# A decoder layer on eight cores: tokens loaded and turned first, keys in one block, then chunk 0, then regrouping and the query bias

## The chip, the cores and the metric

The kernel runs on the 8 cores of one Trainium2 chip. Each core works on two of the 16 sequences and none sends anything to another. The metric is the device time of the slowest core in microseconds (us), as a median over runs.

Each core has five engines, each with its own list of instructions: TensorE (PE) for matrix products, VectorE (DVE), ScalarE (ACT) and GpSimd (POOL) for elementwise work, SyncE (SP) for issuing loads. They wait for each other by semaphores only. POOL issues DMAs too, among them those that add what they load to what lies in memory.

## The reference, cut to what matters

x and the context ctx are 16 sequences of 256 tokens with 512 columns. Three blocks follow each other, each behind a layer norm:

```python
xn = layernorm(x)
# 1: time-mixed attention, 1024 channels
K, V, R = (time_interp(xn, eps_m) @ W_m.T + b_m for m in "kvr")
e  = exp(clip(-relu(decay) * (T - 1 - t) + K));  eu = exp(clip(U + K))
A  = shift(cumsum(e * V)) + eu * V;  B = shift(cumsum(e)) + eu
x  = x + (sigmoid(R) * A / B) @ Wo.T + bo
# 2: cross attention to ctx
Q  = layernorm(x) @ Wq.T + bq;  Kc = ctx @ Wk.T + bk;  Vc = ctx @ Wv.T + bv
x  = x + softmax((Q @ Kc.T + side) / sqrt(32)) @ Vc @ Wo.T + bo
# 3: a feed-forward block with a token shift, a squared relu and a sigmoid gate
```

time_interp adds two neighbouring tokens: eps times the token before and (1 - eps) times the token after the one in question.

## The kernel before, in words

**Products in three parts.** Every product of two float32 matrices is formed from high and low parts in a rounded type: `three` (line 393) issues high x high, high x low and low x high, each 128x128 against 128x512. So each operand needs a *split*: ACT copies it into the rounded type (`high`, L680), and DVE (`rest`, L968) or POOL (`rest`, L1351) subtracts that from the raw value. For large weights ACT writes the negative instead (L699), and a DMA from POOL adds the weight to it: `kvr_add` (L1360), `o_add` (L1366).

**The order of PE's work** is written out by hand (lines 625 to 671): 7 warm-up products; `keys` for the first three quarters of the contraction; `turn1`, 16 transposes of the normalised tokens with the identity `ident`; the fourth quarter of the keys; `regroup` (keys times query weights, four groups of 12 products); then eight chunks of 128 channels, each with `project` for k, v and r (12 products each) and, from chunk 2 on, `output` of the chunk two before. Behind chunk 1's projections stands `query_bias` (12 products). Then come the values, scores and the feed-forward block, which the change leaves alone.

**Banks.** Groups of products take four PSUM banks in turn, in the order of their number n. `bank_left` makes a group wait until the group four before has been read. The other four banks, `acc`, hold the turned tokens until all mixes are formed, and later the attention's sums.

**The head on the other engines.** SP issues all loads in one list (lines 319 to 346): context and key weights by quarters of the contraction (the first key weight in two halves), two quarters of them, then a third, then the tokens `x_sb` in two loads (L305), the fourth quarter, four small tables (L330), query weights, chunk 0's weights, the side scores, two more tables (trem, mask), and weights of chunk 1. Chunks 2 and 3 wait for the last mix rest.

DVE measures the tokens (`statistics`, `aggregate`), POOL forms the reciprocal deviation (`rstd_of`), DVE and ACT normalise half each. After `turn1` ACT copies the turned tokens into `xtp` (`xt_leave`, L691), a tile with a margin of one column on either side. `mix(n)` (lines 992 to 1006) forms one of 12 time-mixed quarters (three matrices k, v, r, four quarters each) in one of four buffers of `mixtmp`: a copy of the last column (L1003, from SBUF), then one operation on 510 columns (L1004) that reads `acc` and `xtp`. ACT splits each (`mix_split`), DVE subtracts for odd n, POOL for even n (`mix_rest`); a buffer is taken again four mixes later. Between the mixes stand the splits and rests of keys (`key_split` L726, `key_remainder` L971), of g, the regrouped keys (`g_split`, `g_remainder`), of the query weights (ACT and POOL), and of the first weights (`first_split`, `first_weight_rest`).

**The chunks.** For chunk c ACT forms two exponentials of k (`exp_u` L742, `exp_e` L747), one of r (`exp_r` L754) and a reciprocal, and in between splits the weights of later chunks, in the order of the table `PARTS`. DVE's `chunk(c)` (lines 1075 to 1114) has two scans of 128x514 with `mask` (L1082, L1100) and some ten shorter operations. Before chunk 0 it forms four column tables (nbr, buk, negw, bvm, lines 1258 to 1261). In chunk 0 it also forms the low part of the query bias, in chunk 1 it adds the bias to the side scores (`bias_side`, L1033).

## Time and profile before

| | us |
|---|---|
| median of 3 runs | 226.88 (226.15 to 229.15) |
| profiled execution, device time | 225.41 |
| its span, core 3, the slowest | 223.6 |
| spans of all cores | 218.4 to 223.6 |
| PE busy, share of the span | 200.3, 90% |
| DVE busy | 174.6, 78% |
| ACT busy | 138.0, 62% |
| POOL busy | 61.4, 27% |

The profile is one execution. Times in it are microseconds from the first instruction of the core's span, and rows are of core 3 unless another is named. A product's record shows its latency; how fast products follow each other is seen from the distance of their starts.

### The profile page before, as it was taken

The page shows a single profiled execution, that of the slowest core. Times are in us where ns is not written, and L with a number is a line of the kernel's source. Part 1 is how long each engine was busy: PE and PEld are TensorE (multiplying, and loading weights), DVE is VectorE, ACT ScalarE, POOL GpSimd, SP SyncE. Part 2 cuts the span into 40 slices and gives each one's busy share as a digit, 9 for nine tenths or more (in the row PEclk, how much of TensorE's full clock was granted, in tenths as well). Part 3 has the DMA queues.
Part 4 walks back from the last instruction along what each step waited for, and adds up shares of the span by engine and source line. Part 5 has one row for each costly group of instructions (what it writes and reads, how often), then busy time and mean ns, then how long its engine had stood idle before and what let it go on. Part 6 is the DMA issues. An engine that isn't in the chain of part 4 may idle for free.

```text
span 223.6 us, 2814 instructions; the slowest of 8 cores (218.4 to 223.6 us)
## 1 busy us (share of the span) xinstructions
PE 200.3 (90%) x935; PEld 163.4 (73%) x935; DVE 174.6 (78%) x295; ACT 138.0 (62%) x249; POOL 61.4 (27%) x77
## 2 busy tenths in 40 slices
PE   6873899864599999999999999979999999899994
PEld 3551888652487888688878888858978879689884
DVE  2226289995969999989898989799855689796885
ACT  3223695767387667787878777475768343339440
POOL 0046737571030303030304101103310236614500
PEclk9699599999599999999999999999999999999999
DMA  4899980005967898994699990991399146000103
GB/s 122 88 281 214 330 287 34 3 0 102 344 157 150 214 218 271 224 301 88 189 226 163 184 228 17 326 238 34 50 262 217 37 54 135 0 3 0 47 0 144
DMA packets 11022, 33.44 MB, mean 150 GB/s; under 512 B 1536, under 2 KB 2816, under 8 KB 9728
## 3 DMA queue, kind: packets, MB, share of 16 engines
q1 hardware_dynamic: 8128, 20.42, 30.6%
q0 software_dynamic: 2880, 12.85, 30.5%
q8 instruction: 8, 0.13, 0.2%
q14 instruction: 6, 0.05, 0.1%
HBM read 32.21 MB, written 1.05 MB: 149 GB/s over the span
## 4 chain that ended last, share of the span: by engine, by line
DVE 30%; PE 29%; ACT 18%; issue 10%; DMA 9%; SPq 2%; POOL 1%; DVEq 0%; ACTq 0%; POOLq 0%
PE bank L395 8%; PE bank L397 8%; PE bank L396 8%; DMA x_sb<-in_x 6%; DMA ring_raw<-in_w_kvr 3%; DVE mixtmp L1003 3%; ACT ring_lo L699 3%; ACT ee L747 2%; DVE ee L1041 2%; DVE rc L1065 2%; DVE sv L1063 2%; DVE sv L1100 2%; ACT ring_hi L712 2%; PE bank L452 2%; DVE mixtmp L1004 2%
## 5 line engine op out<-in xcount | busy, mean ns | idle before, releaser
L1360 POOL DMA_DIRECT2D ring_lo<-in_w_kvr x7 | 6.3, 900 | 54.9 <-ACT ring_lo L699 54.9
L395 PE MATMUL bank<-mix_k_hi,ring_hi 128*128 128x512 f32 x32 | 13.8, 431 | 6.3 <-DMA ring_lo<-in_w_kvr 5.8
L699 ACT ACTIVATE ring_lo<-ring_raw 128x512 fp32r<-128x512 f32 x29 | 17.9, 618 | 0.0
L712 ACT ACTIVATE ring_hi<-ring_raw 128x512 fp32r<-128x512 f32 x21 | 13.0, 619 | 3.9 <-DMA ring_raw<-in_w_kvr 3.9
L395 PE MATMUL bank<-mix_r_hi,ring_hi 128*128 128x512 f32 x32 | 12.6, 394 | 1.5 <-issue 1.1
L395 PE MATMUL bank<-ring_hi,y_hi 128*128 128x512 f32 x32 | 12.6, 395 | 1.2 <-DVE y_lo L968 1.2
L395 PEld LDWEIGHTS bank<-mix_k_hi,ring_hi 128*128 128x128 f32 x32 | 6.5, 204 | 9.6 <-DMA ring_lo<-in_w_kvr 7.5
L395 PE MATMUL bank<-mix_v_hi,ring_hi 128*128 128x512 f32 x32 | 12.5, 391 | 0.9 <-issue 0.9
L396 PE MATMUL bank<-mix_k_lo,ring_hi 128*128 128x512 f32 x32 | 13.2, 412 | 0.0
L397 PE MATMUL bank<-mix_k_hi,ring_lo 128*128 128x512 f32 x32 | 13.1, 410 | 0.0
L396 PE MATMUL bank<-ring_lo,y_hi 128*128 128x512 f32 x32 | 12.6, 394 | 0.0
L397 PE MATMUL bank<-mix_v_hi,ring_lo 128*128 128x512 f32 x32 | 12.5, 390 | 0.0
L397 PE MATMUL bank<-ring_hi,y_lo 128*128 128x512 f32 x32 | 12.5, 390 | 0.0
L396 PE MATMUL bank<-mix_v_lo,ring_hi 128*128 128x512 f32 x32 | 12.5, 390 | 0.0
L397 PE MATMUL bank<-mix_r_hi,ring_lo 128*128 128x512 f32 x32 | 12.5, 390 | 0.0
L396 PE MATMUL bank<-mix_r_lo,ring_hi 128*128 128x512 f32 x32 | 12.5, 389 | 0.0
L1366 POOL DMA_DIRECT2D ring_lo<-in_wo_t x8 | 7.0, 874 | 17.2 <-ACT ring_lo L699 17.0
L680 ACT ACTIVATE y_hi<-yy 128x512 fp32r<-128x512 f32 x8 | 5.1, 634 | 10.3 <-DVE yy L1072 10.3
L747 ACT ACTIVATE ee<-ee,cols_sb 128x512 f32<-128x512 f32 x8 | 5.8, 728 | 9.0 <-DVE ee L1041 9.0
L968 DVE TENSOR_TENSOR ctx_lo<-ctx_raw,ctx_hi 128x512 fp32r<-128x512 f32 x4 | 2.7, 684 | 9.8 <-ACT ctx_hi L680 9.7
L1371 POOL TENSOR_TENSOR rstd<-mv,eps 128x1 f32<-128x1 f32 (+1 forms) x10 | 3.0, 296 | 25.9 <-DVE mv L980 24.3
L1082 DVE TENSOR_TENSOR_SCAN ss<-mask,ee 128x514 f32<-128x514 f32 x8 | 9.8, 1229 | 0.3
(213 smaller groups left out, 687.0 us busy)
## 6 DMA issues: line engine op xcount, KB each, us to landing
ring_raw<-in_w_kvr SPq DMA_DIRECT2D x7, 768.0 KB, 7.5
ring_lo<-in_w_kvr POOLq DMA_DIRECT2D x7, 768.0 KB, 8.4
ring_raw<-in_wo_t SPq DMA_DIRECT2D x8, 256.0 KB, 4.3
ring_lo<-in_wo_t POOLq DMA_DIRECT2D x8, 256.0 KB, 8.3
ctx_raw<-in_ctx_t SPq DMA_DIRECT2D x4, 256.0 KB, 7.1
x_sb<-in_x SPq DMA_DIRECT2D x2, 512.0 KB, 12.7
wqx_raw<-in_xwq SPq DMA_DIRECT2D x4, 256.0 KB, 9.5
wvx_raw<-in_xwv_t SPq DMA_DIRECT2D x1, 1024.0 KB, 7.8
```

Of the source, the lines that this page charges most:

```text
L395: te.matmul(dst, ah, bh, start=first, stop=False)
L396: te.matmul(dst, ah, bl, start=False, stop=False)
L397: return te.matmul(dst, al, bh, start=False, stop=last)
L452: last = te.transpose(acc[k][:, s * P:(s + 1) * P], xn[:, s, k * P:(k + 1) * P], ident[:, :])
L680: sc.activation(dst, src, ACT.Copy).then_inc(done, 1)
L699: sc.activation(dst, src, ACT.Copy, scale=-1.0).then_inc(done, 1)
L712: sc.activation(ring_hi[r][:, j, :], ring_raw[r][:, j, :], ACT.Copy)
L747: sc.activation(ee[:, :, 1:], ee[:, :, 1:], ACT.Exp, bias=cols[:, 1, c:c + 1], scale=MIX["k"]).then_inc(e_exp, 1)
L1003: ve.tensor_copy(mixed[:, :, T - 1:T], xtp[:, k, :, T - 1:T])
L1082: ve.tensor_tensor_scan(flat(ss[c % 2]), mask[:, :], flat(ee), 0.0, ALU.mult, ALU.add).then_inc(s_scan, 1)
L1360: gp.dma_start(ring_lo[c % RING][:, 0:3, :], a["w_kvr"][c], accum_op=ALU.add).then_inc(kvr_rest[c % RING], 16)
L1366: gp.dma_start(ring_lo[r][:, 3, :], a["wo_t"][c], accum_op=ALU.add).then_inc(o_rest[r], 16)
```

## The change

1. *Loads.* `x`, `fside`, context, key weights and query weights are laid out so that each partition's part is contiguous, and loaded two quarters at a time: rows of 4 KB instead of 2 KB. The order is tokens (two loads), one tensor `tables` (identity, trem, cols, xcols, mu), context and key weights by halves, chunk 0's weights, query weights, chunk 1's, the side scores, output weights. Chunk 3's weights wait for the end of regrouping. The mask is no longer loaded but set by POOL.
2. *PE's order.* 20 warm-up products, `turn1` token block by token block, all four quarters of the keys in one block, chunk 0's projections, regrouping, the query bias, then chunks 1 to 7. The banks follow that order, so chunk 0 takes the banks of the keys, and regrouping those of chunk 0.
3. *Mixes.* `xt` has no margins. `mix` has two operations on single columns, which read PSUM, and one on 508 columns.
4. *Lists of ACT, DVE and POOL.* The splits and rests of context and keys weights stand between the mixes; the key splits and rests follow mix 9; the column tables follow mix 5; chunk 0's exponentials precede the query weights' last splits; the splits of chunk 1's weights, the splits and rests of g, and the query bias follow chunk 0. POOL takes all four key weight rests, and the query weight rests behind the last mix rest.
5. *Memory.* g moves to the place of the key weights, ring place 3 to that of the query weights, the attention's temporaries to the old place of g.

```diff
-WARM_UP = 7
+WARM_UP = 20
...
+        ORDER = ([("key", j) for j in range(KC)] + [("k", 0), ("v", 0), ("r", 0)] + [("g", j) for j in range(KC)] + [("bq", 0)]
+                 + [(m, c) for c in range(1, HC) for m in "kvr"])
...
+            two(x_sb, "x", x_in, 0)
+            two(x_sb, "x", x_in, 1)
+            sp.dma_start(tables[:, :], a["tables"]).then_inc(tables_in, 16)
             for h in range(2):
...
+                two(ctx_raw, "ctx_t", ctx_in, h)
+                two(wkx_raw, "xwk_t", wk_in, h)
             for m in "kvr":
                 first_weights(m)
+            for h in range(2):
+                two(wqx_raw, "xwq", wq_in, h)
+            weights_kvr(1)
+            sp.dma_start(fs[:, :, :], a["fside"]).then_inc(fs_in, 16)
             weights_o(0)
             sp.dma_start(bias_row[:, :], a["bo_b"]).then_inc(bo_in, 16)
             weights_o(1)
             sp.wait_ge(mixrest_v, 3 * KC // 2)
             sp.wait_ge(mixrest_p, 3 * KC // 2)
             weights_kvr(2)
+            sp.wait_ge(g_proj, KC)
             weights_kvr(3)
...
             warm_up()
-            keys(range(KC - 1))
             turn1()
-            keys((KC - 1,))
+            keys(range(KC), range(KC))
+            for m in "kvr":
+                project(m, 0)
             for j in range(KC):
                 regroup(j)
-            for c in range(HC):
+            query_bias()
+            for c in range(1, HC):
...
-                ve.tensor_copy(mixed[:, :, T - 1:T], xtp[:, k, :, T - 1:T])
-                ve.scalar_tensor_tensor(out=mixed[:, :, 0:T - 1], in0=seqs(acc[k])[:, :, 1:T],
...
+                ve.tensor_scalar(mixed[:, :, 0:1], seqs(acc[k])[:, :, 1:2], ratio, None, ALU.mult)
+                ve.tensor_copy(mixed[:, :, T - 1:T], seqs(acc[k])[:, :, T - 2:T - 1])
+                ve.scalar_tensor_tensor(out=mixed[:, :, 1:T - 1], in0=seqs(acc[k])[:, :, 2:T], scalar=ratio,
+                                        in1=xt[:, k, :, 0:T - 2], op0=ALU.mult, op1=ALU.add).then_inc(mix_done, 1)
```

ACT's list after (each name is one split, copy or exponential):

```python
normalise_first(2); normalise_first(3); context_split(0); context_split(1)
xt_leave(0); xt_leave(1); mix_split(0); key_weight_split(0); xt_leave(2); xt_leave(3)
mix_split(1); key_weight_split(1); mix_split(2); context_split(2); mix_split(3); context_split(3)
key_weight_split(2); key_weight_split(3); mix_split(4); first_split("k"); mix_split(5); mix_split(6)
first_split("v"); mix_split(7); mix_split(8); mix_split(9)
for j in range(KC): key_split(j)
mix_split(10); first_split("r"); mix_split(11); exp_u(0)
query_weight_split(0); query_weight_split(1); exp_e(0); query_weight_split(2); query_weight_split(3); exp_r(0)
for j in range(3): kvr_split(1, j)
query_bias_high()
for j in range(3): g_split(j); kvr_split(2, j)
g_split(3); o_split(0); bias_high(0)
```

DVE's and POOL's lists after:

```python
# DVE, behind statistics and normalise
mix(0); mix(1); context_rest(0); mix(2); mix_rest(1); context_rest(1); mix(3); context_rest(2)
mix_rest(3); context_rest(3); mix(4); mix(5); # nbr, buk, negw, bvm, memset of ee
mix(6); mix_rest(5); mix(7); mix(8); mix_rest(7); mix(9)
for j in range(KC): key_remainder(j)
mix_rest(9); mix(10); mix(11); mix_rest(11); chunk_begin(0); chunk_end(0)
# then query_bias_rest x4, g_remainder x4, bias_rest(0), bias_side(), chunks 1 to 7
# POOL, behind rstd_of
key_weight_rest(0); key_weight_rest(1); mix_rest(0); key_weight_rest(2); mix_rest(2)
key_weight_rest(3); first_weight_rest(0); mix_rest(4); first_weight_rest(1); mix_rest(6)
mix_rest(8); first_weight_rest(2); mix_rest(10)
for k in range(KC): query_weight_rest(k)
kvr_add(1)
```

## Rows read from the trace of the kernel before

**Rows 1.** Page, part 2: busy tenths of PE in 40 slices of the span.
```profile
PE   6873899864599999999999999979999999899994
```
**Rows 2.** Busy time by engine, 66 to 78 us: PE, PEld, DVE, ACT, POOL, clock, DMA.
```profile
66.00:78.00 12.00, 12.00 (x54) 9.67 (x53) 11.23 (x18) 8.04 (x15) 1.75 (x2) 1.00 0.82 178
```
**Rows 3.** Timeline of PE, chunk 1's first products and chunk 2's first: start, duration.
```profile
58.48 0.80 PE L395 MATMUL bank<-mix_k_hi,ring_hi 128*128 128x512 f32 x1 [5.28 <-DMA ring_lo<-in_w_kvr]
...
62.44 0.39 PE L395 MATMUL bank<-mix_k_hi,ring_hi 128*128 128x512 f32 x1
...
71.40 0.50 PE L395 MATMUL bank<-mix_k_hi,ring_hi 128*128 128x512 f32 x1
```
**Rows 4.** Waits of PE, 0 to 60 us: total, times, longest.
```profile
PE bank L395 <- DMA ring_lo<-in_w_kvr: 5.3, 1, 5.3
PE bank L452 <- ACT xn L684: 4.6, 1, 4.6
```
**Rows 5.** Chain that ended last, in order of time: start, duration.
```profile
4.47 13.22 DMA x_sb<-in_x
...
17.72 1.12 DVE stats L975 x2
...
21.39 1.53 ACT xn L684 x2
```
**Rows 6.** Timeline of ACT, core 3: splits that wait for a load.
```profile
5.37 0.42 ACT L680 ACTIVATE wkx_hi<-wkx_raw 128x256 fp32r<-128x256 f32 x1 [0.91 <-DMA wkx_raw<-in_xwk_t]
...
10.69 0.63 ACT L680 ACTIVATE wkx_hi<-wkx_raw 128x512 fp32r<-128x512 f32 x1 [3.46 <-DMA wkx_raw<-in_xwk_t]
14.11 0.63 ACT L680 ACTIVATE ctx_hi<-ctx_raw 128x512 fp32r<-128x512 f32 x1 [2.79 <-DMA ctx_raw<-in_ctx_t]
```
**Rows 7.** The same on core 5.
```profile
7.83 0.42 ACT L680 ACTIVATE wkx_hi<-wkx_raw 128x256 fp32r<-128x256 f32 x1 [3.14 <-DMA wkx_raw<-in_xwk_t]
...
10.49 0.63 ACT L680 ACTIVATE wkx_hi<-wkx_raw 128x512 fp32r<-128x512 f32 x1
```
**Rows 8.** The same on core 4.
```profile
11.39 0.63 ACT L680 ACTIVATE wkx_hi<-wkx_raw 128x512 fp32r<-128x512 f32 x1 [2.76 <-DMA wkx_raw<-in_xwk_t]
```
**Rows 9.** Busy time in stretches of 2 us; the last three are clock, DMA share, GB/s.
```profile
6.00:8.00 2.00, 1.79 (x7) 1.17 (x8) 1.36 (x3) 0.94 (x2) 0.00 (x0) 0.94 0.89 73
...
14.00:16.00 2.00, 0.95 (x4) 0.50 (x4) 0.69 (x1) 1.22 (x2) 0.60 (x1) 1.00 1.02 379
...
22.00:24.00 2.00, 0.98 (x5) 1.01 (x6) 0.00 (x0) 1.44 (x3) 1.06 (x2) 0.50 0.90 267
```
**Rows 10.** Timeline of ACT: a copy from PSUM, two splits.
```profile
25.83 0.58 ACT L691 ACTIVATE xtp<-bank 128x512 f32<-128x512 f32 x1
...
31.79 1.16 ACT L680 ACTIVATE mix_k_hi<-mixtmp 128x512 fp32r<-128x512 f32 x2
```
**Rows 11.** Groups of instructions, 0 to 60 us: busy, mean ns, idle before.
```profile
L1003 DVE COPY mixtmp<-xtp 128x2 f32<-128x2 f32 x12 | 7.8, 647 | 2.5 <-ACT xtp L691 2.4
```
**Rows 12.** Timeline of DVE: key rests, a mix, a rest, a column table.
```profile
29.59 2.13 DVE L971 SCALAR_TENSOR_TENSOR key_lo<-bank,xcols_sb,key_hi 128x512 fp32r<-128x512 f32 x3
...
34.27 1.25 DVE L1003 COPY mixtmp<-xtp 128x2 f32<-128x2 f32 x1
35.44 0.68 DVE L1004 SCALAR_TENSOR_TENSOR mixtmp<-bank,xtp 128x510 f32<-128x510 f32 x1
...
52.64 0.16 DVE L1258 TENSOR_SCALAR nbr<-cols_sb 128x8 f32<-128x8 f32 x1
```
**Rows 13.** Timeline of POOL: subtractions.
```profile
25.34 3.75 POOL L1351 TENSOR_TENSOR wqx_lo<-wqx_raw,wqx_hi 128x512 fp32r<-128x512 f32 x3 [0.55 <-ACT wqx_hi L680]
...
33.77 1.73 POOL L1351 TENSOR_TENSOR ring_lo<-ring_raw,ring_hi 128x512 fp32r<-128x512 f32 x1
```
**Rows 14.** Timeline of SP: the first of the small loads' issues.
```profile
11.70 0.65 SPq L330 DMA_DIRECT2D ident_sb<-in_ident  x1
```
**Rows 15.** Line 1360, the seven accumulating loads of chunk weights.
```profile
DMA to landing us min/median/max: 6.9/8.4/10.4
```

More of the change, by code:

```diff
@@ L45 @@
 TABLES = "natural_log_exp_and_others"
-WARM_UP = 7
+WARM_UP = 20
 SLOT = KC * C * 4
+TABLE_COLS = P + T + 5 * HC + 5 * KC
 def decoder(nc, a, out):
@@ L460, in regroup @@
                     pe.wait_ge(key_rest, k + 1)
-                    last = three(ring_bank(KC + j)[:, :], cut(wqx_hi, wqx_lo, k, j), whole(key_hi, key_lo, k),
+                    last = three(ring_bank(GROUP["g", j])[:, :], cut(wqx_hi, wqx_lo, k, j), whole(key_hi, key_lo, k),
                                  k == 0, k == KC - 1)
@@ L896, in _ @@
+            first_split("r")
+            mix_split(11)
+            exp_u(0)
+            query_weight_split(0)
+            query_weight_split(1)
+            exp_e(0)
+            query_weight_split(2)
+            query_weight_split(3)
+            exp_r(0)
+            for j in range(3):
+                kvr_split(1, j)
+            query_bias_high()
+            for j in range(3):
+                g_split(j)
+                kvr_split(2, j)
             g_split(3)
+            o_split(0)
```

383 lines of the change are left out of this document (167 added, 216 removed).

## The prediction

> **What bounds the kernel now.** I read the page's forty slices first, then the waits of TensorE, then its timeline and the chain of waits up to 60 us. In the slices [rows 1] PE stands at 9 nearly everywhere from slice 12 on; its holes lie in the first eleven, some 61 us. From 66 to 78 us it is busy for 12.00 of 12 us, while DVE is for 11.23 and ACT for 8.04 [rows 2]. So PE bounds from chunk 1 on, DVE stands close behind, and the change decides only when chunk 2 can start. The first product of chunk 2 starts at 71.40 us in the profiled execution [rows 3]; all PE work behind it is the same in both kernels. The whole forecast is a comparison with this one time.
>
> What delays that point: PE waits 5.3 us for the accumulating DMA of chunk 1's low parts and 4.6 us for the normalised tokens [rows 4]. The chain gives the tokens 13.22 us from issue to landing [rows 5], behind six other loads. After a long wait the clock is at the lower of its two levels, 1.2 instead of 2.4 GHz: 0.50 is granted at 22 to 24 us, behind the wait for the tokens [rows 9], and behind the other wait chunk 1's products start 0.43 us apart from 58.48 us, 9 of them in 3.96 us, and 0.23 us apart from 62.44 us on [rows 3]. Nine at 0.2285 us take 2.06 us, so that costs 1.9 us.
>
> **The head.** The tokens go first. Of before I take two bounds for "1 MB landed" (I call it X). By bytes: the second key weight completes the first 1.05 MB, and its split starts at 10.69 us on core 3, 10.49 us on core 5 and 11.39 us on core 4 [rows 6 to 8]. By transfers: tokens in rows of 4 KB are 256 pieces, as many as the first context quarter and the first half of a key weight, and the split of the latter starts at 5.37 us on core 3 and 7.83 us on core 5 [rows 6, 7]. While the DMA share is 0.89 they bring 73 GB/s at 6 to 8 us, and 379 GB/s at 14 to 16 us [rows 9]; no row says whether pieces or bytes were slow there. For the slowest core X lies between 7.8 and 11.4 us; I take 9.2, nearer to the middle than to either.
>
> From X to the first tokens turned: before, 5.2 us pass from the second statistics (17.72) to the end of the normalisation (21.39 + 1.52) [rows 5]. The four aggregates now wait one by one (0.3 us more) and only the last four of 16 transposes follow, about 0.4 us with the hop. That is 5.9 us, so the turn, which I call zero below, is at 15.1 us, against 26 us before (the first copy of turned tokens on ACT starts at 25.83 [rows 10]). There is a floor under it: ACT's list has the first two context splits ahead of that copy, and 1.8 MB must have landed for them. On core 3 the third context quarter (1.3 MB in all) is in at 14.11 us and the tokens' second half (2.6 MB) at 17.7 [rows 5, 6], so 1.8 MB at about 15.5 us there, if bytes decide.
>
> **The mixes.** The margins of xtp go, and each tiny copy from SBUF becomes two from PSUM. The 12 copies take 7.8 us, 647 ns each, for two elements a partition [rows 11]; another such small operation, nbr, takes 0.16 us [rows 12]. The copy at 34.27 us ends at 35.52 us, just when a POOL subtraction ends at 35.50, and the mix itself, which reads PSUM, takes 0.68 us at 35.44, across the start of POOL's next [rows 12, 13]. So 6 us of waits go and 12 more small operations come. No row has a small operation from PSUM: it costs between nothing, hidden in the pipeline, and the copies' 0.65 us; I take 0.1, as the nearest row that reads PSUM, the mix, does not wait. The Trainium skill, "SBUF — State Buffer", section "Who interferes with whom", says that a DVE instruction with two SBUF inputs, or in a two-port mode, and a GpSimd instruction block each other entirely, and one with at most one SBUF input outside those modes does not. By that rule the trace agrees (0.68 us for the mix, 1.25 us for the copy), and the rule speaks against another part of this change too, which stands under the rivals.
>
> **Stage by stage, from the turn at zero.** Durations start to start: ACT split 0.53 [rows 10]; mix 0.75, of which 0.6 for its long operation; key rest 0.71, other DVE subtraction 0.60 [rows 12]; POOL subtraction 1.25 [rows 13]; ACT's copy from PSUM 0.47 by the same rows as its 0.58 alone [rows 10]. ACT copies two quarters (1.6), DVE mixes twice, ACT splits mix 0 and key weight 0 (3.3), POOL's rest ends at 4.7. Keys can start at 4.75: at the lower clock for 3.7 us, then 0.23 us each, but the fourth quarter needs POOL's key weight 3, so they end at 17.5. Before, three quarters of the keys were done behind the loads; now 48 products start at about 20 us.
>
> DVE reaches mix 4 at 10.3, since each rest waits for a POOL operation, and ACT's split of key weight 2 ends at 9.8. POOL then has key 2, mix 2, key 3, first weight k and mix 4 to subtract: five at 1.25 us, and 0.9 us in which DVE holds it off, ends at 17.4. Mix 8 needs that buffer (0.75), mix rest 7 waits for the next POOL operation (to 19.2), mix 9 ends at 20.0, its split at 20.6. Only then does ACT split the keys (0.7) and DVE form the first rest (0.75): 22.1. Chunk 0 waits for this, as it takes the keys' bank. PE has then been idle for 4.6 us, after which the rows show the lower clock, so k takes 8.6 products in 3.7 us and 3.4 in 0.8: k ends at 26.7, v 2.74 us later at 29.4, r at 32.2.
>
> The last mix and its rest are behind the four key rests on DVE and end at 28.7, POOL's at 29.9. Then POOL has four query weight rests: 5.0 us, and chunk 0 on DVE puts a clip, another, a scan of 1.23 and an addition between them, 2.5 us, so 37.4. Regrouping group 0 could run from 32.2 and ends at 38.1 instead of 34.9. Groups 1 to 3 and the query bias are 4 x 2.74 = 10.96: chunk 1 at 49.0. I take 49.3, as the tiny column operations (rival B) may cost some of their price.
>
> Chunk 1 then starts at 15.1 + 49.3 = 64.4 us and chunk 2 36 products of 0.2285 us later, at 72.6 us, against 71.40. That is 1.2 us later. The profiled execution took 225.41 us, 1.8 more than its span of 223.6; with the change 226.6. The median of three runs, 226.88, stands 1.47 above that execution, so I forecast 228.1 us.
>
> **Edits that I cost at nothing.** Six small loads become one: their issues, of 0.65 us and more, lie at 11.70 us and later on SP's queue [rows 14], and nothing waits for them. The mask is set by POOL, which waits for the tokens then; without that cover it would add about one subtraction, 1.25 us, to the first rests. Twenty warm-up products, at the 0.43 us of the lower clock, end by 10 us, ahead of the first turns at 12; if they ran on past them, the excess would be added. Chunk 1's accumulation is now issued on POOL behind the query weight rests and ACT's six splits (36.1), at 37.4. Such a load lands 6.9 to 10.4 us after issue [rows 15], at 44.3 to 47.8, ahead of 49. If the stage were 3 us shorter this DMA would end last. Chunk 2's follows g_split 2 and is issued at 45, needed at 57. Chunk 3's load now waits for all of regrouping, its splits end near 61 and its landing near 69, against a need at 68: up to 1 us. The bias on the side scores is in DVE's idle time ahead of chunk 1; the output's weights and the query weights' loads are in long before. SP's wait for regrouping holds only loads of chunks 3 and later. Nothing of chunks 2 to 7 moves otherwise.
>
> **Rivals.** A, faster: the transfers were slow by pieces, and rows of 4 KB bring both the tokens (6.5) and the context (12) early. The turn is at 12.3, and with few holds on POOL the stage is 46, where chunk 1's DMA ends it: chunk 2 at 66.5 us, 4.9 us sooner, 222.0 us (219.5 to 224.5 with X of 5.4 on all cores or of 8). For it speaks the row of 73 GB/s at a DMA share of 0.89; against it that later transfers of the same rows reached 379 GB/s [rows 9].
>
> B, slower: the shared hold between DVE and POOL. Four column operations (nbr, buk, negw, bvm) ran from 52.64 us [rows 12], when POOL had nothing to subtract; they now stand between mix 5 and mix 6, where POOL has five subtractions queued, and they read SBUF. If each waits for one, as the copies do, that is 5.0 us, of which mix 8's own wait takes 3.3: 1.7 us. If chunk 0's scans and additions then hold POOL at each step, the query rests end 1.5 us later. The stage is 52, the floor of the context makes the turn 16.5: chunk 2 at 76.7, 5.3 later, 232.2 us. It decides once chunk 1 starts after 63.2 us, the point of no change.
>
> C, the earlier tokens give nothing: the context's landing holds ACT, whatever X is. The turn is at 15.9, chunk 2 at 73.4, 2.0 later, 228.9 us. This is the forecast with another cause.
>
> **How the numbers follow.** Forecast 0.42, A 0.27, B 0.21, C 0.10. A's middle lies just beyond 2%, which is about what a measurement of this kernel can tell from no change (222.3 and 231.4 us). I give faster 0.22 (0.19 of A and a little of the forecast, should its holes be shorter), slower 0.26 (B, with chunk 3's wait on top of the forecast), same 0.52. The range cuts off A's lower tail and takes in B: 220.5 to 233.0. The likeliest case alone has 225 to 231, from X of 7.8 to 11.4 us.
>
> **What the profile after would show.** Right: tokens turned at 14 to 16 us on the slowest core; key products from about 20 us; a PE hole of 3 to 5 us ahead of chunk 0, released by key_lo; a second in regrouping's first group, released by wqx_lo; chunk 1 at 64 us with no wait for its DMA; the small mix operations at 0.2 us. Wrong: keys that run before 17 us, no hole ahead of chunk 0, or chunk 1 before 61 us would make it faster than I say; column operations of a microsecond each, or a PE wait for chunk 3's DMA of over 1 us, slower.

## The result, and the profile after

The changed kernel takes 229.28 us (median of 20 executions), the kernel before 227.38 in the 20 beside them. As in some executions a die runs at a lower clock or a core comes late, the ratio is formed without those over 1.5% above their kernel's fastest (14 of the kernel before, 2 of the changed one; the medians are then 225.42 and 229.22 us), and experiments are compared by the spans of the cores whose mean granted clock was over 0.935, each kernel against the kernel before on the same chip. The ratio is 1.017, with a 95% interval of 1.014 to 1.020: slower, by 3.8 us, which is less than the 2% below which the forecast speaks of "same". The forecast was 228.1 us with a range of 220.5 to 233.0. By all 20 executions of each the medians are only 1.9 us apart; by the mean core the change costs 4.0 us (first row of the table of experiments).

The profiled execution took 229.67 us; before, 225.41. By core:

```profile
core: us from the first to the last instruction, mean granted TensorE clock
core 0: 222.9 us, clock 0.969
core 1: 227.9 us, clock 0.963
core 2: 222.9 us, clock 0.969
core 3: 225.8 us, clock 0.962
core 4: 225.1 us, clock 0.955
core 5: 226.1 us, clock 0.962
core 6: 225.7 us, clock 0.955
core 7: 222.9 us, clock 0.969
```

The page of the slowest, core 1, in forty slices of 5.7 us:

```profile
PE   8627966969999999779999999989999999899994
PEclk9995997997999999979999999999999999999999
DMA  6999500127089699995098992795199236000103
```

Beside [rows 1], PE's holes in the first eleven slices stand at other places and sum to a little less, though 13 more warm-up products count as busy there. But there is a new pair of 7s in slices 17 and 18, at 91 to 103 us, where before had none, and the clock row has a 7 in slice 18. The waits of PE say the same. Up to 70 us, and from 70 us on (waited for; us in total, times, longest):

```profile
PE bank L375 <- POOL wkx_lo L1323: 4.3, 1, 4.3
PE bank L375 <- issue: 4.3, 1, 4.3
...
PE bank L375 <- POOL wqx_lo L1323: 1.8, 2, 1.1
```

```profile
PE bank L375 <- DMA ring_lo<-in_w_kvr: 3.4, 2, 3.0
```

The wait for chunk 1's accumulation, 5.3 us in [rows 4], is gone, and of the one of 4.6 us for the tokens 1.9 and 1.2 us are left, for the two halves of the normalised tokens. In their place stand a wait for the first key weight's rest, the hole ahead of chunk 0, two short ones in regrouping, and, late, 3.0 us for chunk 4's accumulation and 0.4 for chunk 3's. Behind chunk 1 the kernel before waited 0.5 us for all of them. PE's timeline gives the stations (start, us, engine, line, operation, idle time before it):

```profile
18.39 0.77 PE L375 MATMUL bank<-ctx_hi,wkx_hi 128*128 128x512 f32 x1 [4.34 <-POOL wkx_lo L1323]
...
36.23 0.47 PE L375 MATMUL bank<-mix_k_hi,ring_hi 128*128 128x512 f32 x1 [4.26 <-issue]
...
48.76 0.50 PE L375 MATMUL bank<-key_hi,wqx_hi 128*128 128x512 f32 x1 [1.10 <-POOL wqx_lo L1323]
...
63.74 0.39 PE L375 MATMUL bank<-mix_k_hi,ring_hi 128*128 128x512 f32 x1
...
71.90 0.39 PE L375 MATMUL bank<-mix_k_hi,ring_hi 128*128 128x512 f32 x1
...
98.53 0.72 PE L375 MATMUL bank<-mix_k_hi,ring_hi 128*128 128x512 f32 x1 [2.96 <-DMA ring_lo<-in_w_kvr]
```

The profile names no releaser for the hole ahead of chunk 0. VectorE's line shows one: the four key rests start at 35.38 us, the first is done near 36.1 by its share of the 2.73, and chunk 0's first product starts at 36.23.

```profile
35.38 2.73 DVE L942 SCALAR_TENSOR_TENSOR key_lo<-bank,tables_sb,key_hi 128x512 fp32r<-128x512 f32 x4 [1.27 <-ACT key_hi L684]
```

Chunk 1 starts at 63.74 us and chunk 2 at 71.90, against 71.40 in [rows 3]: half a microsecond. The rest of the 4.3 us by which this core's span is longer (227.9 against 223.6) lies behind chunk 2: 156.0 us from there to the end, against 152.2 before. The mean over the eight cores tells it a little differently: chunk 2 starts at 70.9 us instead of 69.0, and the stretch behind it lasts 154.0 instead of 152.2. In the kernel before chunk 2 starts at 66.1 to 71.4 us, by core; in the changed one at 69.8 to 71.9. Comparing slowest with slowest hides 1.4 us of that. Each side is one execution.

What lies behind PE's wait at 98.53: ScalarE's list in chunk 1, and POOL's and SyncE's DMA issues.

```profile
71.69 0.63 ACT L670 ACTIVATE ring_hi<-ring_raw 128x512 fp32r<-128x512 f32 x1 [1.52 <-DMA ring_raw<-in_w_kvr]
```

```profile
76.31 1.09 POOL L1332 DMA_DIRECT2D ring_lo<-in_w_kvr  x1 [12.30 <-ACT ring_lo L657]
...
85.85 0.86 POOL L1332 DMA_DIRECT2D ring_lo<-in_w_kvr  x1 [7.56 <-ACT ring_lo L657]
```

```profile
84.30 0.43 SPq L342 DMA_DIRECT2D wvx_raw<-in_xwv_t  x1
```

Chunk 3's raw weights can't be loaded before regrouping has let go of the query weights' place. ScalarE waits for them until 71.69, and their accumulation is issued at 76.31, 4.4 us behind chunk 2's start (before, 1.9 us). That wait for raw weights is the smaller part of it: over the eight cores the accumulation leaves 4.24 to 4.63 us behind chunk 2's start, and on the five of them where ScalarE waits only 0.4 to 0.9 us, at 4.24 or 4.25. The larger part, 1.6 us by the starts in ScalarE's timeline, is another edit, of the table `PARTS`: chunk 3's first split stood in chunk 0's part of ScalarE's list and now stands in chunk 1's, so that one split more and r's exponential are done ahead of the accumulation. Another 0.7 us is VectorE's product yy, for which ScalarE waits between the splits and which comes that much later behind chunk 2's start. Chunk 4's accumulation is issued at 85.85, 1.6 us behind the 1 MB of value weights. That is 13.95 us behind chunk 2's start, against 13.54 before, so it leaves little later. But it takes 12.6 us to land, where before it took 10.0 for the same bytes, 1.0 us behind the value weights. The table of windows shows the transfers half idle first and crowded then (us, PE, PEld, DVE, ACT, POOL busy, clock, DMA share, GB/s; core 6, 1.9 us of wait):

```profile
58.00:66.00 8.00, 8.00 (x37) 6.61 (x36) 3.35 (x5) 3.63 (x8) 1.73 (x2) 1.00 0.41 78
...
74.00:82.00 8.00, 8.00 (x37) 6.60 (x36) 6.52 (x11) 7.15 (x13) 1.77 (x2) 1.00 0.70 190
90.00:98.00 8.00, 6.12 (x26) 4.68 (x25) 7.46 (x11) 6.61 (x13) 1.27 (x2) 0.97 1.03 271
```

On core 3 of the kernel before:

```profile
74.00:82.00 8.00, 8.00 (x36) 6.58 (x36) 7.40 (x12) 5.25 (x10) 1.04 (x2) 1.00 1.01 237
```

Its transfers were as busy from 82 to 98 us (a share of 0.93 to 1.08), but had moved more from 74 to 82. That the 2.6 us of longer landing come of this shift is argued from these windows, not shown by a run of its own.

The wait has a second price. Here are two windows of core 1 (227.9 us), one behind its short waits in regrouping (1.10 and 0.73 us, the second ahead of 50.46) and one behind its wait for chunk 4:

```profile
52.00:54.00 2.00, 2.00 (x6) 1.60 (x5) 1.97 (x5) 1.46 (x3) 0.00 (x0) 0.50 0.72 111
...
100.00:102.00 2.00, 2.00 (x6) 1.55 (x5) 0.00 (x0) 0.00 (x0) 0.00 (x0) 0.50 0.89 181
```

and the same two of core 0 (222.9 us):

```profile
52.00:54.00 2.00, 2.00 (x10) 1.67 (x9) 1.86 (x5) 1.36 (x3) 0.00 (x0) 1.00 0.53 55
...
100.00:102.00 2.00, 2.00 (x11) 1.65 (x10) 1.51 (x3) 1.97 (x4) 0.00 (x0) 1.00 1.03 211
```

A grant of 0.50 is the lower level, 1.2 GHz, where PE starts 6 products in 2 us instead of 10 or 11. Each such stretch is worth 1.7 us (2 us times one minus the clock, summed over its windows). Cores 1, 5 and 6 have one in regrouping and one behind chunk 4, cores 3 and 4 only the latter, and cores 0, 2 and 7, at 222.9 us each, have neither.

### The profile page after: what moved, and what is told of

It reads as the page before. It is cut to its first block, busy times and chain, and to the rows that moved or that the text cites. A ratio compares the mean times of both kernels' runs of the same rounds, so it can differ in the third digit from the quotient of the medians.

```text
span 227.9 us, 2827 instructions; the slowest of 8 cores (222.9 to 227.9 us)
## 1 busy us (share of the span) xinstructions
PE 204.9 (90%) x948; PEld 168.1 (74%) x948; DVE 176.3 (77%) x303; ACT 137.2 (60%) x248; POOL 66.4 (29%) x80
## 4 chain that ended last, share of the span: by engine, by line
PE 32%; DVE 21%; ACT 18%; DMA 13%; POOL 8%; issue 7%; DVEq 0%; ACTq 0%; POOLq 0%
PE bank L375 10%; PE bank L376 10%; PE bank L377 10%; DMA ring_lo<-in_w_kvr 6%; DMA ring_raw<-in_w_kvr 5%; POOL wqx_lo L1323 3%; DMA x_sb<-in_x 3%; ACT ring_lo L657 2%; ACT ring_hi L670 2%; DVE rc L1035 2%; DVE ee L1011 2%; ACT ee L704 2%; DVE sv L1033 1%; DVE yy L1042 1%; DVE xn L956 1%
## 5 line engine op out<-in xcount | busy, mean ns | idle before, releaser
L657 ACT ACTIVATE ring_lo<-ring_raw 128x512 fp32r<-128x512 f32 x29 | 17.9, 618 | 0.0
L375 PEld LDWEIGHTS bank<-mix_k_hi,ring_hi 128*128 128x128 f32 x32 | 6.6, 207 | 10.4 <-issue 4.7
L376 PE MATMUL bank<-mix_k_lo,ring_hi 128*128 128x512 f32 x32 | 13.9, 434 | 0.0
L377 PE MATMUL bank<-mix_k_hi,ring_lo 128*128 128x512 f32 x32 | 13.7, 427 | 0.0
L375 PE MATMUL bank<-ring_hi,y_hi 128*128 128x512 f32 x32 | 12.6, 395 | 0.6 <-DVE y_lo L939 0.6
L376 PE MATMUL bank<-ring_lo,y_hi 128*128 128x512 f32 x32 | 12.6, 394 | 0.0
L946 DVE BATCH_NORM_STATS2 stats<-x_sb 128x6 f32<-128x512 f32 x12 | 8.2, 684 | 5.1 <-DMA x_sb<-in_x 4.9
L1011 DVE SCALAR_TENSOR_TENSOR ee<-tables_sb,negw,bank 128x512 f32<-128x512 f32 x8 | 6.0, 745 | 7.2 <-ACT eu L699 7.1
L375 PE MATMUL bank<-ctx_hi,wkx_hi 128*128 128x512 f32 x16 | 7.3, 458 | 4.3 <-POOL wkx_lo L1323 4.3
L1056 DVE TENSOR_TENSOR_SCAN ss<-mask,ee 128x514 f32<-128x514 f32 x8 | 10.8, 1350 | 0.3
```

The source lines that it names most:

```text
L375: te.matmul(dst, ah, bh, start=first, stop=False)
L376: te.matmul(dst, ah, bl, start=False, stop=False)
L377: return te.matmul(dst, al, bh, start=False, stop=last)
L657: sc.activation(dst, src, ACT.Copy, scale=-1.0).then_inc(done, 1)
L946: ve.bn_stats(stats[:, s, :], x_sb[:, s, :]).then_inc(st_done, 1)
L1011: ve.scalar_tensor_tensor(out=ee[:, :, 1:], in0=trem[:, :].unsqueeze(1).to_broadcast([P, BT, T]), scalar=negw[:, c:c + 1], in1=seqs(ring_b ...
```

## The experiments

"Starts" below are means over those cores of the profile, in us: first key product, chunk 0, chunk 1, chunk 2; then the stretch from chunk 2 to the end, and PE's waits for accumulations in it (nearly all ahead of chunks 3 and 4; on ten cores of four runs 0.2 to 1.4 us ahead of chunk 6 too). "Span" is the mean over those cores in all executions, less that of the kernel before on the same chip (their uncertainty: some 0.3 us where the number has no mark, 0.4 to 0.8 where it has a ~). Three runs with few such cores or none in the profile stand in the text alone.

| kernel | keys | chunk 0 | chunk 1 | chunk 2 | to the end | waits | span |
|---|---|---|---|---|---|---|---|
| changed | 18.4 | 36.2 | 62.7 | 70.9 | 154.0 | 2.2 | +4.0 |
| chunk 4 before 3 | 18.7 | 36.0 | 62.2 | 70.4 | 154.2 | 2.3 | +3.7 |
| columns later | 18.8 | 35.7 | 62.0 | 70.2 | 153.3 | 1.9 | +2.6 |
| query rests early | 18.7 | 36.5 | 60.3 | 68.5 | 153.8 | 2.4 | +0.9 |
| value weights early | 17.9 | 35.7 | 62.1 | 70.2 | 153.3 | 2.0 | ~+3.8 |
| margins from SBUF | 18.2 | 39.9 | 65.9 | 74.0 | 153.5 | 1.9 | ~+7.4 |
| columns, query, value | 18.4 | 35.3 | 59.2 | 67.4 | 153.3 | 1.3 | ~+0.3 |
| three of the head | 16.4 | 34.2 | 58.4 | 66.6 | 153.0 | 2.1 | -0.9 |
| head and loads | 16.5 | 34.2 | 58.1 | 66.3 | 153.2 | 2.0 | -0.7 |

The theory after the result: the head is as forecast, and the loss sits in the late stretch, where chunk 3's late load sets off a jam of transfers. The rival: the late waits are chance, or come from ScalarE's list alone.

**The changed kernel again.**

> The changed kernel once more, as the measure for the other runs on this chip. Theory: chunk 2 starts at about 72 us on the slowest core (71.90 in the first profile, 71.40 before), and from there to the end it takes 154 to 156 us instead of 152.2, since chunk 3's and chunk 4's products wait for their DMAs (0.4 and 3.0 us there). Ratio to the kernel before 1.014 to 1.020. Rival (the first profile's waits for DMAs were chance): the waits of chunks 3 and 4 together under 1 us.

Measured: 230.23 us, ratio 1.013 (1.003 to 1.022). All eight cores waited for chunk 4's accumulation, 0.8 to 4.3 us. Not chance.

**Chunk 4's weights ahead of chunk 3's on SyncE.**

```diff
-            sp.wait_ge(g_proj, KC)
-            weights_kvr(3)
...
-            weights_kvr_after(4)
+            weights_kvr_after(4)
+            sp.wait_ge(g_proj, KC)
+            weights_kvr(3)
```

> Only SP's list changes: chunk 4's weights are loaded ahead of chunk 3's, so they don't wait for the end of regrouping behind it. Theory (chunk 3's load is late because it waits for regrouping, and it shares its time with chunk 4's load right behind it, which together push the accumulations of chunks 3 and 4 back): chunk 3's raw weights land about 7.5 us after issue instead of 11, PE's waits for DMAs after 70 us fall from 3.4 to under 1 us, and the time falls by 2.5 to 3.5 us, a ratio to the kernel before near 1.003. Rival (ACT's list or the traffic of POOL's queue sets them): PE still waits 2 us or more for chunk 4, ratio 1.012 to 1.018.

Measured: 229.33 us, ratio 1.014 (1.009 to 1.019). Chunk 4 still waited 1.7 to 3.2 us, and chunk 3's accumulation still left 4.2 to 4.8 us behind chunk 2's start (at 75.7 us on core 3). My theory, as I had put it, fell: the order of these two loads is not the cause. What was left was ScalarE's list and the whole traffic.

**The column operations behind mix 9.** The four small operations and the memset move from between mix 5 and mix 6 to behind mix 9.

> The four column operations and the memset move from behind mix 5 to behind mix 9, where DVE waits for the keys and POOL is about done. Theory (they are held by POOL's subtractions, 1.06 and 1.26 us for the first and the third, but mix 8 has to wait for POOL's rest of mix 4 anyway): mix 6 starts 2.2 us earlier, mix 8 at most 0.5 us, chunk 1 at most 0.5 us, ratio unchanged within 0.3%. Rival B of the prediction (their price reaches the end): chunk 1 starts 1.7 us earlier, ratio 0.7% lower.

Measured: 227.69 us, ratio 1.009 (1.003 to 1.014). From the first key product to chunk 0's k it is 16.95 to 16.99 us on the eight cores instead of 17.80 to 17.84, so rival B's first part costs 0.9 us of PE's start. That lies between the two expectations, 0.5 and 1.7 us; the mean span fell by 1.4. Two of the four were held, as core 1 of the changed kernel shows (VectorE's timeline, then POOL's):

```profile
25.09 1.06 DVE L1209 TENSOR_SCALAR nbr<-tables_sb 128x8 f32<-128x8 f32 x1
26.07 0.15 DVE L1210 TENSOR_TENSOR buk<-tables_sb 128x8 f32<-128x8 f32 x1
26.15 1.26 DVE L1211 TENSOR_SCALAR negw<-tables_sb 128x8 f32<-128x8 f32 x1
27.33 0.16 DVE L1212 TENSOR_SCALAR bvm<-tables_sb 128x8 f32<-128x8 f32 x1
```

```profile
24.83 1.30 POOL L1323 TENSOR_TENSOR mix_k_lo<-mixtmp,mix_k_hi 128x512 fp32r<-128x512 f32 x1
26.09 1.30 POOL L1323 TENSOR_TENSOR wkx_lo<-wkx_raw,wkx_hi 128x512 fp32r<-128x512 f32 x1
27.35 1.29 POOL L1323 TENSOR_TENSOR ring_lo<-ring_raw,ring_hi 128x512 fp32r<-128x512 f32 x1
```

Each held one ends where a POOL subtraction ends and the next begins. The one right behind it slips through at 0.15 us, so these four cost 2.3 us of VectorE's time and not four times 1.25.

**Query weights split and subtracted early.** The splits go behind mix splits 5 and 8 on ScalarE, the rests ahead of the last weight rest and mix rest 10 on POOL.

```diff
             mix_rest(8)
-            first_weight_rest(2)
-            mix_rest(10)
             for k in range(KC):
                 query_weight_rest(k)
+            first_weight_rest(2)
+            mix_rest(10)
```

> ACT splits the query weights behind mixes 5 and 8, and POOL subtracts them behind mix rest 8, where it was idle for 6.2 us; nothing of them is left beside chunk 0. Theory (these four subtractions, 6.77 us beside chunk 0's scans, hold the first regrouping group): PE's waits for wqx_lo (1.8 us) go, DVE's first scan takes 1.2 instead of 2.2 us, chunk 1 starts 1.8 us earlier, if no mix is later. The ratio then falls by 0 to 0.8%, since chunk 3's load is only as much earlier as regrouping ends. Rival (something else is late there next, the exponentials' banks or DVE's rests of g): a new PE wait of 1 us or more ahead of chunk 1, and chunk 1 less than 1 us earlier.

Measured: 225.57 us, ratio 1.001 (0.995 to 1.007): by the ratio it gives back the whole loss within the interval, by the mean span 3.1 of the 4.0 us. No wait of PE for query rests is left, and VectorE's first scan takes 1.23 us instead of 2.20, as the theory had it. In the changed kernel POOL was idle for 6.2 us ahead of 40.69, and then made the rests beside chunk 0's scans:

```profile
40.69 1.29 POOL L1323 TENSOR_TENSOR ring_lo<-ring_raw,ring_hi 128x512 fp32r<-128x512 f32 x1 [6.19 <-ACT ring_hi L640]
...
43.63 6.77 POOL L1323 TENSOR_TENSOR wqx_lo<-wqx_raw,wqx_hi 128x512 fp32r<-128x512 f32 x4
```

and with the edit, on core 2:

```profile
35.27 5.42 POOL L1323 TENSOR_TENSOR wqx_lo<-wqx_raw,wqx_hi 128x512 fp32r<-128x512 f32 x4
```

1.69 us each there, 1.36 here, in the idle time. Chunk 1 starts 2.4 us earlier in the table. Of that, 1.8 us are the waits in regrouping. The rest is the low stretch in regrouping, which no core of this run has: 1.7 us on three cores of eight, 0.6 on the mean. That I had not priced.

**Value weights earlier.** Their load moves to the front of chunk 5's.

```diff
             weights_o(2)
+            sp.dma_start(wvx_raw[:, :, :], a["xwv_t"]).then_inc(wv_in, 16)
             weights_kvr_after(5)
             weights_kvr_after(6)
             weights_o_after(3, 0)
-            sp.dma_start(wvx_raw[:, :, :], a["xwv_t"]).then_inc(wv_in, 16)
```

> SyncE loads the value weights of the context (1 MB) ahead of chunk 5's weights, at about 72 us, instead of behind output weight 3 at 84.3 us. Theory A (traffic): in the changed kernel the transfers stand nearly idle at 74 to 82 us and saturated at 82 to 99, so chunk 4's accumulation (issued 85.9) takes 12.6 us to land; with 1 MB less in its way it lands in 9 to 10 us, PE's wait on it falls from 1.5-3.0 us to under 1 on every core, and the kernel gains 1.5 to 3 us (ratio to the kernel before 1.003 to 1.010). Theory B (ScalarE's list): the splits of chunks 3 and 4 are late whatever the transfers do, the accumulation of chunk 4 is issued no earlier and its landing is bound by its own size and chunk 6's load; the wait stays above 1.5 us and the time stays within 1 us of the changed kernel.

Measured: mean span +3.8 us against +4.0. The load went out at 62.5 us, not at 72, as the wait ahead of it is passed with the query bias. None of the four cores in the table's means waited for chunk 4 any more; instead they waited 0.2, 1.5, 1.9 and 2.4 us for chunk 3, and two of them 0.8 and 1.2 us for chunk 6. Core 6:

```profile
74.00:82.00 8.00, 8.00 (x36) 6.29 (x34) 6.31 (x11) 6.21 (x12) 1.73 (x2) 1.00 1.02 232
82.00:90.00 8.00, 5.65 (x26) 4.66 (x26) 7.14 (x12) 6.07 (x11) 1.72 (x2) 1.00 0.97 222
```

The share at 74 to 82 us rose from 0.70 to 1.02, and the wait moved ahead by a chunk with the megabyte. So theory A is right in that these bytes decide which chunk waits, and wrong about the gain: chunk 3's accumulation leaves no earlier, by ScalarE's list (4.2 to 4.8 us behind chunk 2's start), and now travels beside them.

**The mixes' margins read from SBUF.** `seqs(acc[k])[:, :, 1:2]` and its twin become `xt[:, k, :, 1:2]`: the same values, but from the copy in SBUF.

> The two tiny operations of each mix (its first and last token, 4 elements a row) read the turned tokens in SBUF instead of in PSUM. Theory A (held at the shared port): each of them that meets a running GpSimd instruction is held until that one ends, as the columns' operations were at 1.06 and 1.26 us in the changed kernel where they cost 0.15 from PSUM; two per mix, twelve mixes, GpSimd busy through most of the stage: 0.3 to 1.2 us each where they are held, 5 to 12 us on VectorE's chain to chunk 0, chunk 0's k product 3 to 8 us later and the time 3 to 8 us longer. Theory B (what held the columns was their place in the list, not the memory): they stay at 0.1 to 0.2 us and the time does not move by more than 0.5 us.

Measured: chunk 0 at 39.9 us, 3.7 us later, and the mean span another 3.4 us longer than the changed kernel's. VectorE's groups on core 2 from 12 to 40 us, with the edit:

```profile
L973 DVE TENSOR_SCALAR mixtmp<-xt_sb 128x2 f32<-128x2 f32 x10 | 7.1, 712 | 4.6 <-ACT xt_sb L649 4.6
L974 DVE COPY mixtmp<-xt_sb 128x2 f32<-128x2 f32 x10 | 2.7, 267 | 0.0
```

and in the changed kernel:

```profile
L973 DVE TENSOR_SCALAR mixtmp<-bank 128x2 f32<-128x2 f32 x12 | 1.8, 153 | 5.1 <-ACT xt_sb L649 4.6 <-POOL mix_v_lo L1323 0.6
L974 DVE COPY mixtmp<-bank 128x2 f32<-128x2 f32 x12 | 1.8, 149 | 0.0
```

153 ns from PSUM and 712 from SBUF for two elements a partition, and again the second of a pair mostly slips through (267). Where the margins are read from is worth 3.7 us at chunk 0. Theory A holds, at the lower end of its 3 to 8 us.

The Trainium skill, "SBUF — State Buffer", section "Who interferes with whom", lets VectorE and GpSimd block each other when VectorE has two SBUF inputs or is in a two-port mode. By that rule the trace agrees for the mixes: their operations on PSUM take 0.14 to 0.16 and 0.67 to 0.69 us on core 1, POOL busy or not. The section names copy and tensor_scalar, which these two operations are, among those that can enter such a mode; with a single SBUF input it would be the mode that holds them. No run here separates mode and input.

**The context ahead of the mixes.** Splits of context 0 and 1 go ahead of ScalarE's normalisation, key weight 0 ahead of the turned tokens, key weight 1 ahead of mix 0's split; VectorE's context rests 0 and 1 ahead of mix 0.

> ScalarE rounds the first half of the context and of the key weights ahead of the turned tokens, and VectorE subtracts the context's ahead of the mixes, in idle time from 9 to 15 us. Theory A (key inputs late behind mixes): the first key product comes 1.5 to 3 us earlier than zero + 4.1, but the keys of the second half (k = 2, 3) still wait for their rests, and chunk 0's k is bound by the chain of splits behind the keys; chunk 0's k product moves 0.5 to 1.5 us earlier and the time falls by as much. Theory B (the stage is bound by ScalarE and VectorE's whole list): the work is only moved into idle time, so the whole list is shorter by what is moved (about 4 splits of 0.65 us and 2 rests of 0.7 us) and chunk 0's k comes 2 to 3 us earlier. Against both: the tokens' normalisation is held up by the moved work and the turn starts later; then nothing is gained.

Measured (by the stations ahead of 40 us, as from 44 us on the profile's granted clock is 0.81): first key product 16.3 us on the mean of eight cores (2.1 earlier), chunk 0 at 35.0 (1.2 earlier). Mean span +2.5 us (~0.8), from six cores. That is theory A's size. Of the 2.1 us at the keys 0.8 don't reach chunk 0, as theory A expected of the chain of splits and rests; no row here separates that.

**Columns, query weights and value weights together.**

> Columns behind mix 9, query weights' splits and rests early, value weights loaded early, all three. If the gains add (0.9 us at chunk 0's k, 2.4 to 3 us to chunk 1 of which the first may be part, 1.5 to 3 us at chunk 4 where theory A of the value weights holds): 3.5 to 5.5 us below the changed kernel, 224 to 226 us, ratio to the kernel before 0.985 to 1.0. If the wait on chunk 4's accumulation is fed by chunk 1 coming earlier (the wait grows by what is won ahead of it), the gains do not add: 226 us or more, ratio above 0.997, with PE waiting 3 us or more before chunk 4.

Measured: chunk 2 at 67.4 us, mean span +0.3. The sum of the three alone is 1.4 + 3.1 + 0.2 = 4.7 us against 3.7 measured, within their uncertainties of it. No core waited 3 us; the wait ahead of chunk 4 is gone, and there are 0 to 1.5 us ahead of chunk 3 and, on three cores, 0.4 to 1.4 ahead of chunk 6.

**Chunk 3 in chunk 0's place.** A table `KVR_PLACE = (0, 1, 2, 0, 3, 1, 2, 3)` replaces `c % RING`, so that chunk 3's weights need not wait for regrouping; chunk 4's do, and chunk 7's wait for chunk 4's products.

> Chunk 3's weights go into the place of chunk 0's, free at about 45 us, instead of the query weights' old place, free at 60.7; chunk 4's take that one, chunk 7's load waits for chunk 4's products. Theory A (the late load of chunk 3 sets the tail off): ScalarE no longer waits 1.5 us for chunk 3's raw weights at 71.7, the accumulation of chunk 3 is issued by 1.5 us earlier than 4.4 us after chunk 2's start and before chunk 5's raw weights have gone, PE waits on no accumulation for over 0.5 us in chunks 3 to 5, and the mean of the cores' spans falls by 1.5 to 2.5 us below the changed kernel's (mean +4.0 us against the kernel before). Theory B (the query weights' accumulations and the value weights' crowd the transfers whatever the order): the wait on chunk 4's accumulation stays above 1.5 us as with the order of chunks 3 and 4 exchanged on SyncE, and the spans stay within 0.7 us of the changed kernel's.

Measured, on cores 0 to 3, whose granted clock was 0.92 to 0.94: the mean span is 3.4 us (~0.5) above the kernel before's; waits of 1.4, 0.6, 0 and 1.1 us for chunk 4. Chunk 3's accumulation left at 4.24 us behind chunk 2's start on core 1, where it had been 4.4 in the changed kernel. The wait for raw weights was gone, but in its place ScalarE waited 1.35 us for VectorE's yy, which stands in its list between chunk 3's splits. So the late load alone costs 0.2 us there, and the accumulation is late by ScalarE's list of chunk 1, which now holds all of chunk 3's splits. The theory after the result is wrong in that: not the late load but the list makes chunk 3's accumulation late. Against the changed kernel's +4.0, taken on another chip, the gain in time is not above the uncertainty: theory A's 1.5 to 2.5 us are unlikely by that, and B's waits of over 1.5 us are not met either. No run moves the split back into chunk 0's part.

**Rows of 2 KB again.** Each load of two quarters at the head becomes two of one.

> Each load of two quarters at the head (tokens, context, key and query weights) becomes two loads of a quarter, 2 KB to a row of 128, in the same order; the forecast took the tokens' landing to be the same for either. Theory A (the transfers' start bounds the landing, not the row): the tokens are in at 8.0 to 9.2 us and the first key product starts at 17.5 to 19.5 us as in the changed kernel, plus at most 0.3 us for 8 more issues on SyncE. Theory B (long rows carry the landing): the tokens' last quarter is in at 10 us or later (as the last of the kernel before, 10.0 to 13.2), the first key product comes 1.5 us or more later.

Measured on the same chip as the run before, which has the changed kernel's head: first key product at 19.2 us on the mean core against 18.3, so 0.9 later, between the two theories. In the eight profiles with that head the mean is 18.0 to 18.9, so the difference is not large beside the scatter. VectorE's first statistics start at 6.6 us instead of 6.1 on the mean core, those of the tokens' second half at 8.9 instead of 8.0. Core 1, with rows of 2 KB:

```profile
4.00:6.00 2.00, 2.00 (x7) 1.53 (x7) 0.00 (x0) 0.00 (x0) 0.00 (x0) 1.00 0.57 46
```

and in the changed kernel:

```profile
4.00:6.00 2.00, 2.00 (x6) 1.51 (x6) 0.00 (x0) 0.00 (x0) 0.00 (x0) 1.00 1.02 327
```

Core 1 shows the difference at its largest. From 2 to 6 us all eight cores average 154 GB/s with rows of 2 KB (46 to 299 in a window of 2 us), 229 with rows of 4 KB in the run before on that chip (121 to 352) and 222 in the changed kernel's first profile (107 to 327). So slumps like the 73 GB/s of [rows 9] are deeper and more frequent with short rows, and not absent with long ones. Rows and number of transfers changed together, so which of the two it is stays open.

**The three edits of the head together.**

> The three edits ahead of chunk 1 together: columns behind mix 9, query weights' splits and rests early, first half of context and key weights ahead of the turned tokens; nothing in the order of the loads is changed. Theory A (the late stretch adds to the head, it is not fed by it): the gains measured alone add, 1.4 us by the columns, 3 us by the query weights, 1.2 us by the context on the mean of the cores' spans, chunk 2 starts at 65 to 66 us on the mean core instead of 70.9, PE still waits 1 to 2.5 us on an accumulation in chunk 3 or 4, and the time is 223 to 225 us, ratio to the kernel before 0.98 to 0.995. Theory B (what is won ahead is lost at the accumulations, which the transfers pace): chunk 2 at 65 to 66 us but waits of 4 us or more in chunks 3 and 4, ratio 0.995 to 1.005.

Measured: the gains add up to 4.9 us of the expected 5.6. Chunk 2 starts at 66.6 us, chunk 4 still waits 1.2 to 2.8 us, and the mean span is 0.9 us (0.3) below the kernel before's. Only in one of six executions, the profiled one, are all eight cores above the 0.935: 223.06 us, where the kernel before, on other chips, had medians of 226.9 and 227.4, or the 225.4 that its ratio is formed with. Its slowest and its fastest core:

```profile
core 1: 221.3 us, clock 0.969
...
core 3: 217.6 us, clock 0.976
```

This version beats both kernels on the mean core, by 0.9 and 4.9 us. The time itself, 0.98 to 0.99 of the kernel before's, rests on that one execution and has no interval.

**The head and the loads together.** The same, with chunk 3 in chunk 0's place and the value weights right behind chunk 5's load.

> The same three edits, and the loads put in another order: chunk 3's weights in the place of chunk 0's, chunk 4's in the query weights' old place, chunk 7's behind chunk 4, the context's value weights right behind chunk 5's. Theory A (the late stretch costs the changed kernel 1.8 us on the mean core by its waits on accumulations): the waits in chunks 3 to 5 sum to under 0.7 us on every core, the stretch from chunk 2 to the end is 152 to 152.8 us as in the kernel before (153 to 156 in the changed one), and this kernel is 1 to 2 us faster than the three edits alone, 221 to 223.5 us, ratio 0.97 to 0.985. Theory B (transfers pace the accumulations in any order): waits of over 1 us stay and the two kernels are within 0.7 us of each other.

Measured: mean span -0.7 us, as good as without (-0.9). The wait for chunk 4 is gone and one of 0.6 to 2.8 us for chunk 3 is there, on every core of the means, and on three of them 0.2 to 1.1 us for chunk 6. On core 7, POOL issues chunk 3's accumulation at 70.59, 4.25 us behind chunk 2's start, and SyncE has sent off chunk 5's weights and the value weights just ahead of it:

```profile
70.59 0.86 POOL L1334 DMA_DIRECT2D ring_lo<-in_w_kvr  x1 [12.13 <-ACT ring_lo L659]
```

```profile
66.59 0.33 SPq L301 DMA_DIRECT2D ring_raw<-in_w_kvr  x1
66.96 0.43 SPq L342 DMA_DIRECT2D wvx_raw<-in_xwv_t  x1
```

Theory B held: within 0.7 us. Of the four runs that move loads alone or on top of another version, none gains more than its uncertainty; in each order an accumulation ends last. That the late stretch has more bytes to move between 60 and 98 us than it has slack for is how I read this. It is not shown, as in all of them ScalarE's list lets chunk 3's accumulation go only 4.0 to 4.8 us behind chunk 2's start.

**What a late wait costs.** From ten profiles, 70 cores in all, I fitted the stretch from chunk 2 to the end: 151.6 us, plus 0.68 us for each us of wait for accumulations, plus 0.98 us for each us lost to the low clock between 64 and 200 us; what is left scatters by 0.3 us. A fit shows what goes together, not what causes it. 46 cores without a late low stretch have 152.9 us, 24 with one 154.8. By the fit the changed kernel's core 1, with 3.39 us of waits and 1.7 of clock, should take 155.6; it took 156.0.

## Why the prediction was right in direction and short in size

**The head: right.** The tokens' second half was in at 9.0 us on core 3, the latest of the eight (9.2 forecast), and the turned tokens were there at 13.6 to 15.2 us (15.1 for the latest). From the first copy of turned tokens (14.29 on core 1) it is 4.1 us to the keys (4.75 forecast), 21.9 to chunk 0's k (22.1), 29.4 to the end of mix rest 10 (29.9). The hole ahead of chunk 0 was 4.3 us (4.6), the mixes' small operations 0.15 us long and 0.07 from start to start (0.1 taken). Rival A's condition, rows of 4 KB making the transfers fast, was partly met, as the 2 KB run shows, but on the three cores where VectorE waited for the tokens' second half it came at 8.0 to 9.0 us and not at 6.5. Rival C did not happen: the context was in ahead of ScalarE.

**Regrouping: right in sum, wrong in its parts.** Chunk 1 came 49.4 us behind the turn on core 1, 49.3 forecast. But on the five cores without a low stretch in regrouping the same stretch is 1.6 us shorter; the stages' sum was too long by that (the query rests took 6.8 us with the holds, not 7.5), and on core 1 a low stretch of 1.7 us filled it up. That it fitted on core 1 is luck. The clock behind waits of only 1.1 and 0.7 us was in no term.

**Chunk 2: forecast 1.2 us later than before, measured 0.5 on the slowest core, and 1.9 on the mean core.** The comparison was made with core 3 of the kernel before, the slowest of a spread of 5 us.

**The tail: the mis-sized term.** The forecast said of chunk 3's load that its landing would be "up to 1 us" late, and that nothing of chunks 2 to 7 moves otherwise. For chunk 3 that held: its splits were to end near 61 us from the turn, which is 76.1, its accumulation went out at 76.31, and the wait was 0.4 us. For chunk 4 it did not: 2.96 us on core 1. The step that failed is that each load was priced by its own landing time, 6.9 to 10.4 us [rows 15], with nothing said of what travels beside it; chunk 4's took 12.6. By the fit, the 3.4 us of waits, 2.9 more than on core 3 of the kernel before, cost some 2.0 us and the low clock behind them another 1.7: 3.6 of the 3.8 us by which core 1's tail is longer. On the mean core the tail is 1.8 us longer. What made the landing longer is argued, and stays open: the runs that moved loads moved the wait and did not remove it.

**The number was nearer than its parts.** For the profiled execution the sum said 226.6 us and 229.67 was measured: 0.7 us less at chunk 2 (71.90 against 72.6), 3.8 more behind it. The forecast of 228.1 added 1.47 us to that sum, since the first profiled execution stood so far below its median. The new one stood 0.4 above its own. So some 1.9 of the 3.1 us were made good by two executions' places among the others, which is luck. Measured by the mean core, the change cost 4.0 us where 1.2 was forecast.

**Rival B** had both its mechanisms right and each smaller than priced. The columns cost 0.9 us instead of 1.7. The query rests beside chunk 0's scans took 6.77 us, 1.4 over the 5.42 of idle time; the forecast had put 2.5 us of holds there and rival B 1.5 on top. Moving both takes back 1.4 and 3.1 us, about as much as was lost, with nothing of the change undone. Most of that is won ahead of chunk 2; the longer tail stays (153.0 to 153.8 us in the versions with these moves, 152.2 before).

## What to carry to other kernels

Before moving a load behind a longer stage, look at the bytes between its new place and the point of need, the accumulations and the neighbours' loads too: here the wait stood at the next transfer (2.96 us) and not at the moved one (0.4). Look also for the list of the engine that prepares the transfer; here a split moved by one chunk made it later (1.6 us) than the late load did (0.4 at most). If two engines hold each other up, put the helper's large operations into its idle time (6.2 us stood open 3 us ahead of the place where they cost 1.7 instead of 1.36 us each), and let small operations read PSUM or stand where the other engine is idle. And compare kernels by all cores: the slowest core of one execution hid that the mean had moved four times as far at that point.

## What the runs showed of the hardware that I had not expected

- A low stretch of the clock behind short waits: 1.10 and 0.73 us, 1.7 us apart, on three of eight cores, while four with the same pattern kept 1.00 (on the eighth the first wait was 0.3 us). Behind a wait of 1.8 to 3.0 us that ends at 96 to 99 us it fell on five cores of eight, not behind one of 1.5 to 2.2 us on the other three, and in the version with the three edits, with waits of 1.2 to 2.8 us, on none. Each cost 1.7 us. What decides which core falls was not settled.
- Of small operations in a row on VectorE that read SBUF beside a busy POOL, about every other one is held until POOL's instruction ends (1.06, 0.15, 1.26, 0.16 us, and 712 and 267 ns in the mean of ten pairs).
- With rows of 2 KB in the first loads the transfers brought 154 GB/s from 2 to 6 us on the mean of eight cores, with half as many loads in rows of 4 KB 229 on the same chip; one window with 2 KB brought 46 GB/s at a DMA share of 0.57, one with 4 KB 107 at 1.09.
